# Softmax sums one tile ahead, last context from PSUM, three output tiles by accumulating DMA: an attention gate on eight cores

**Profiler page.** How to read it: one execution, slowest core, us unless ns; L and a number is a source line. 1 busy time by engine, 2 the same in 40 slices (tenths; PEclk the granted TensorE clock), 3 DMA queues, 4 the chain that set the end, 5 groups by cost and what they waited for, 6 DMA issues and landing times.

```text
span 450.3 us, 7140 instructions; the slowest of 8 cores (448.9 to 450.3 us)
## 1 busy us (share of the span) xinstructions
PE 413.3 (92%) x2282; PEld 213.7 (47%) x2282; DVE 368.7 (82%) x630; ACT 294.6 (65%) x634; POOL 141.8 (31%) x153
## 2 busy tenths in 40 slices
PE   5747789999999999999999999999999999999960
PEld 0214345544444545445454545455455456756640
DVE  3974996787988989999999999999787996357755
ACT  1617778877786886878768777756767875355301
POOL 4533445222222313223122122433344454223302
PEclk9979899999999999999999999999999999889995
DMA  8502113452534344354453453776997878435504
GB/s 225 160 4 47 32 29 59 76 89 51 91 68 75 65 77 74 68 95 70 70 95 67 75 93 57 131 128 115 257 159 130 143 126 153 84 61 95 95 9 186
DMA packets 22055, 42.57 MB, mean 95 GB/s; under 512 B 3136, under 2 KB 3200, under 8 KB 22016
## 3 DMA queue, kind: packets, MB, share of 16 engines
q0 software_dynamic: 18432, 33.56, 43.5%
q1 hardware_dynamic: 3584, 8.52, 5.8%
HBM read 6.42 MB, written 2.10 MB: 19 GB/s over the span
## 4 chain that ended last, share of the span: by engine, by line
PE 68%; DVE 17%; issue 7%; ACT 5%; DMA 2%; POOL 0%; DVEq 0%; ACTq 0%; SPq 0%
PE ps L911 30%; PE ps L942 30%; DVE cacc L731 3%; PE ps L924 2%; DVE weight L751 2%; ACT e_ring L540 2%; DVE keep L619 2%; DVE t_ring L711 2%; DVE stats L591 2%; PE ps L916 2%; PE ps L962 2%; DMA store<-xt 2%; DVE xl L633 1%; ACT store L516 1%; DVE store L847 1%
## 5 line engine op out<-in xcount | busy, mean ns | idle before, releaser
L421 POOL DMA_DIRECT2D zsum<-e_ring x128 | 110.7, 883 | 276.7 <-ACT e_ring L540 248.0
L711 DVE SCALAR_TENSOR_TENSOR t_ring<-ps,shift 128x512 f32<-128x512 f32 x128 | 87.4, 685 | 46.9 <-PE ps L911 22.1
L911 PE MATMUL ps<-xh 128*128 128x512 f16 (+3 forms) x288 | 106.5, 370 | 13.3 <-ACT store L516 7.2
L536 ACT ACTIVATE eh_ring<-t_ring 128x512 f16<-128x512 f32 x128 | 80.5, 629 | 41.3 <-DVE t_ring L711 29.0
L516 ACT ACTIVATE store<-ps,nbias 128x512 f32<-128x512 f32 x128 | 86.8, 680 | 30.8 <-DVE weight L751 28.9
L911 PE MATMUL ps<-xl,xh 128*128 128x512 f16 (+3 forms) x288 | 106.5, 370 | 0.0
L911 PE MATMUL ps<-xh,xl 128*128 128x512 f16 (+3 forms) x288 | 106.3, 370 | 0.0
L942 PE MATMUL ps<-eh_ring,xTh 128*128 128x512 f16 x256 | 97.7, 382 | 0.0
L942 PE MATMUL ps<-eh_ring,xTl 128*128 128x512 f16 x256 | 97.5, 381 | 0.0
L942 PE MATMUL ps<-el_ring,xTh 128*128 128x512 f16 x256 | 97.5, 381 | 0.0
L719 DVE TENSOR_TENSOR el_ring<-e_ring,eh_ring 128x512 f16<-128x512 f32 x128 | 87.7, 686 | 11.5 <-ACT e_ring L540 10.6
(11 more groups left out here) (95 smaller groups left out, 308.2 us busy)
## 6 DMA issues: line engine op xcount, KB each, us to landing
zsum<-e_ring POOLq DMA_DIRECT2D x128, 256.0 KB, 3.3
store<-xt SPq DMA_DIRECT2D x8, 512.0 KB, 9.7
store<-xq SPq DMA_DIRECT2D x4, 512.0 KB, 8.5
out<-store SPq DMA_DIRECT2D x6, 256.0 KB, 2.3
out<-store SPq DMA_DIRECT2D x1, 512.0 KB, 3.4
w1T<-w1t SPq DMA_DIRECT2D x1, 64.0 KB, 11.7
w2T<-w2t SPq DMA_DIRECT2D x1, 64.0 KB, 11.3
b1c<-b SPq DMA_DIRECT2D x1, 0.2 KB, 10.6
```

What stands on the lines that cost most here:

```text
L421: nc.gpsimd.dma_start(zsum[:, z_copy[v], cols(tile.blk)], e_ring[:, v % E_SLOTS, :], accum_op=ALU.add).then_inc(z_added[v % E_SLOTS], 16)
L536: nc.scalar.activation(eh_ring[:, v % RING, :], t_ring[:, v % EXPONENTS, :], ACT.Exp).then_inc(eh_done, 1)
L711: nc.vector.scalar_tensor_tensor(t_ring[:, tile.v % EXPONENTS, :], ps[:, tile.bank, :], float(2.0 ** (-2 * XS)), shift[:, cols(tile.blk)], ...
L911: last = nc.tensor.matmul(ps[:, slot, new:], a[:, k, m:m + P], c[:, k, n:n + BLK - new], start=(k == 0 and a is xh and c is xh), stop=(k = ...
```

**Old kernel.**

- time, median of 3 runs: 452.08 us (451.8 to 452.49)
- time of the profiled execution: 452.11 us
- its span, slowest core: 450.3 us (cores: 448.9 to 450.3)
- TensorE matmul busy: 413.3 us, 92%
- VectorE busy: 368.7 us, 82%
- ScalarE busy: 294.6 us, 65%
- GpSimd busy: 141.8 us, 31%
- granted TensorE clock, mean of the core: 0.967

**Reference program.**

```python
B, C, H, W = x.shape                      # 4, 256, 64, 64
mu = jnp.mean(x, axis=1, keepdims=True)
var = jnp.var(x, axis=1, keepdims=True)
x_norm = (x - mu) * jax.lax.rsqrt(var + EPS)
x_flat = x_norm.reshape(B, C, H * W)
correlation = jnp.einsum('bcn,bcm->bnm', x_flat, x_flat)
attn = jax.nn.softmax(correlation, axis=-1)
context = jnp.einsum('bcm,bnm->bcn', x_flat, attn).reshape(B, C, H, W)
s = jnp.mean(context + x, axis=(2, 3))
h = jax.nn.relu(s @ w1.T + b1)
cw = jax.nn.sigmoid(h @ w2.T + b2)
out = x + gamma * (context * cw[:, :, None, None])
```

**Change tried.** Sums: for own block `i`, `gather_sums` and `own_sums` come one tile earlier, `spread_sums` too, and `normalise_context` follows. For the last block the sums are gathered two tiles before the end; the final tile is not added to `zsum` by DMA, and its fp16 parts `eh` and `el` are multiplied with a column of constants straight into the same PSUM columns. The constant is 2^-14 in place of 2^-25, and the rest of the scale goes into the reciprocals.

Last context: the last block's reciprocals are copied from PSUM to SBUF by ScalarE (`z_wide`). The context that has been added up so far is normalised from `cacc`; the last four tiles' context is normalised out of PSUM, with channel sums of its own, and the gate's first product takes these as two more matmuls. The two parts are added by VectorE afterwards.

Output: VectorE makes five pieces, not six. For the other three, `x` is copied from device memory to `out` beforehand, ScalarE multiplies the context by the gate, and GpSimd issues DMAs that add the product onto `out`.

```diff
@@ -26,6 +26,7 @@
 XS = 6
 ES = 13
 ZS = ES + 12
+Z_DOWN = 14
 VAR_SAFE = 1e-3
 
 
@@ -158,6 +159,8 @@
 
     z_copy, z_prior, newest = {}, {}, {}
     for tile in by_v:
+        if tile.v == by_v[-1].v:
+            continue
         z_copy[tile.v] = tile.t % Z_COPIES
         z_prior[tile.v] = newest.get((tile.blk, z_copy[tile.v]))
         newest[tile.blk, z_copy[tile.v]] = tile.v
...
@@ -237,7 +241,7 @@
         xsum = sb("xsum", [P, CH], F32)
         osum = sb("osum", [P, CH], F32)
         base = sb("base", [P, CH], F32)
-        csum = sb("csum", [P, CH, QB], F32)
+        csum = sb("csum", [P, CH, QB + 1], F32)
         ctot = sb("ctot", [P, CH], F32)
         pool_in = sb("pool_in", [P, CH], F32)
         w1T = sb("w1T", [P, CH, R], F32)
...
@@ -335,7 +340,9 @@
         ez_done = sem("ez_done")
         y_ld = [sem(f"y_ld{j}") for j in range(QB)]
         y_done = sem("y_done")
-        y_pool = sem("y_pool")
+        filled = sem("filled")
+        y_added = sem("y_added")
+        cn_last = sem("cn_last")
         gated = sem("gated")
         y_out = sem("y_out")
 
@@ -354,6 +361,10 @@
             for s, value in waits:
                 eng.wait_ge(s, value)
             eng.sem_inc(passed, 1)
+
+        FILLED = [(QB - 2, 1), (QB - 1, 0), (QB - 1, 1)]
+        WHOLE = [(j, k) for j in range(QB) for k in range(CH) if (j, k) not in FILLED]
+        z_wide = e_ring[:, by_v[-1].v % E_SLOTS, :]
 
         def copies_by(tile):
 
@@ -377,18 +388,15 @@
             sp.dma_start(gam[:], gamma.rearrange("(a g) -> a g", a=1).broadcast_to([P, 1])).then_inc(par_in, 16)
 
             wait_apart(sp, (w_done, OTHERS))
-            for j in range(QB):
+            for j in range(QB - 1):
                 sp.dma_start(y[:, j], xq[j]).then_inc(y_ld[j], 16)
-
-            for j in [*range(QB - 2), QB - 1, QB - 2]:
-                if j == QB - 1:
-                    wait_apart(sp, (y_pool, CH))
-                    sp.dma_start(out[j], y[:, j]).then_inc(y_out, 16)
-                    continue
-                for k in range(CH):
-                    wait_apart(sp, (y_done, j * CH + k + 1))
-                    sp.dma_start(out[j][:, k], y[:, j, k]).then_inc(y_out, 16)
-            sp.wait_ge(y_out, 16 * (CH * (QB - 1) + 1))
+            for j, k in FILLED:
+                sp.dma_start(out[j][:, k], xq[j][:, k]).then_inc(filled, 16)
+
+            for n, (j, k) in enumerate(WHOLE):
+                wait_apart(sp, (y_done, n + 1))
+                sp.dma_start(out[j][:, k], y[:, j, k]).then_inc(y_out, 16)
+            sp.wait_ge(y_out, 16 * len(WHOLE))
 
         @block.gpsimd
         def _(pool):
@@ -396,8 +404,9 @@
             nc.gpsimd.memset(half[:], -0.5).then_inc(consts, 1)
             nc.gpsimd.memset(ones[:], 1.0).then_inc(consts, 1)
             nc.gpsimd.memset(ones16[:], 1.0).then_inc(consts, 1)
-            nc.gpsimd.memset(zones[:], float(2.0 ** -ZS)).then_inc(consts, 1)
-            pool.wait_ge(consts, 5)
+            nc.gpsimd.memset(zones[:], float(2.0 ** -Z_DOWN)).then_inc(consts, 1)
+            nc.gpsimd.memset(zones16[:], float(2.0 ** -Z_DOWN)).then_inc(consts, 1)
+            pool.wait_ge(consts, 6)
             nc.gpsimd.affine_select(out=identf[:], in_=identf[:], compare_op=ALU.not_equal, fill=1.0, base=0,
                                     pattern=[[-1, P]], channel_multiplier=1).then_inc(consts, 1)
 
@@ -431,18 +440,18 @@
             for tile in tiles[TURNED:]:
                 if tile.kind == "turn" and tile.t == CH - 1:
                     low_transposed(place[tile.row])
-                if tile.v is not None:
+                if tile.v in z_copy:
                     add_sums(tile)
 
-            wait_apart(pool, (y_ld[QB - 1], 16))
-            for k in range(CH):
-                wait_apart(pool, (gated, k + 1))
-                nc.gpsimd.tensor_tensor(y[:, QB - 1, k, :], y[:, QB - 1, k, :], weight[:, cols(k)], ALU.add
-                                        ).then_inc(y_pool, 1)
+            wait_apart(pool, (filled, 16 * len(FILLED)))
+            for n, (j, k) in enumerate(FILLED):
+                wait_apart(pool, (gated, n + 1))
+                nc.gpsimd.dma_start(out[j][:, k], weight[:, cols(n)], accum_op=ALU.add).then_inc(y_added, 16)
+            pool.wait_ge(y_added, 16 * len(FILLED))
 
         @block.scalar
         def _(act):
-            act.wait_ge(consts, 6)
+            act.wait_ge(consts, 7)
             nc.scalar.copy(identh[:], identf[:]).then_inc(par_done, 1)
 
             def normalise(i):
@@ -561,6 +570,9 @@
                 if tile.k == OWN0 + 2:
                     act.wait_ge(wcol_ps, 1)
                     nc.scalar.copy(w_pair[:, :, 0], ps[:, SIDE, W_COL:W_COL + NT]).then_inc(wh_done, 1)
+            act.wait_ge(zb_done, QB)
+            act.wait_ge(el_done, by_v[-1].v + 1)
+            nc.scalar.copy(z_wide, ps[:, side_bank(QB - 1), :]).then_inc(zw_done, 1)
             act.wait_ge(h_ps, 1)
             nc.scalar.activation(hid[:], ps[0:R, SIDE, H_COL:H_COL + 1], ACT.Relu, bias=b1c[:], scale=1.0 / N
                                  ).then_inc(hid_done, 1)
@@ -571,8 +583,9 @@
 
             act.wait_ge(gchain, 6)
             act.wait_ge(wl_cast, NB)
-            for k in range(CH):
-                nc.scalar.activation(weight[:, cols(k)], cacc[:, k, cols(QB - 1)], ACT.Copy, scale=gcw[:, k:k + 1]
+            act.wait_ge(cn_last, 1)
+            for n, (j, k) in enumerate(FILLED):
+                nc.scalar.activation(weight[:, cols(n)], cacc[:, k, cols(j)], ACT.Copy, scale=gcw[:, k:k + 1]
                                      ).then_inc(gated, 1)
 
         @block.vector
...
@@ -757,9 +770,10 @@
                 dve.wait_ge(zs_done, i + 1)
                 nc.vector.reciprocal(rz[:], ps[:, side_bank(i), 0:TPB]).then_inc(rchain, 1)
                 dve.wait_ge(rchain, 3 * i + 1)
-                nc.vector.tensor_copy(rz_pair[:, 0, :], rz[:]).then_inc(rchain, 1)
+                nc.vector.tensor_scalar(rz_pair[:, 0, :], rz[:], float(2.0 ** (ZS - Z_DOWN)), None, ALU.mult).then_inc(rchain, 1)
                 dve.wait_ge(rchain, 3 * i + 2)
-                nc.vector.tensor_tensor(rz_pair[:, 1, :], rz[:], rz_pair[:, 0, :], ALU.subtract).then_inc(rchain, 1)
+                nc.vector.scalar_tensor_tensor(rz_pair[:, 1, :], rz[:], float(2.0 ** (ZS - Z_DOWN)), rz_pair[:, 0, :],
+                                               ALU.mult, ALU.subtract).then_inc(rchain, 1)
                 dve.wait_ge(rchain, 3 * i + 3)
                 if i:
                     dve.wait_ge(zb_done, i)
@@ -770,12 +784,26 @@
             def normalise_context(i):
 
 
-                dve.wait_ge(zb_done, i + 1)
-                dve.wait_ge(acc_done, OWN_ACC0 + i + 1)
+                if i < QB - 1:
+                    dve.wait_ge(zb_done, i + 1)
+                    dve.wait_ge(acc_done, OWN_ACC0 + i + 1)
+                    by = ps[:, side_bank(i), :]
+                else:
+                    dve.wait_ge(zw_done, 1)
+                    dve.wait_ge(acc_done, OWN_ACC0)
+                    by = z_wide
                 for k in range(CH):
                     to = cacc[:, k, cols(i)]
-                    nc.vector.scalar_tensor_tensor(to, to, float(2.0 ** -(XS + ZS)), ps[:, side_bank(i), :], ALU.mult, ALU.mult,
+                    nc.vector.scalar_tensor_tensor(to, to, float(2.0 ** -(XS + ZS)), by, ALU.mult, ALU.mult,
                                                    accum_out=csum[:, k, i:i + 1]).then_inc(cn_done, 1)
+
+            def last_context():
+
+                dve.wait_ge(pv_done, by_v[-1].v + 1)
+                for k in range(CH):
+                    nc.vector.scalar_tensor_tensor(t_ring[:, k, :], ps[:, acc_bank(len(accs) - 1) + k, :], float(2.0 ** -(XS + ZS)),
+                                                   z_wide, ALU.mult, ALU.mult,
+                                                   accum_out=csum[:, k, QB:QB + 1]).then_inc(cn_done, 1)
 
             def low_weight(j):
                 dve.wait_ge(wh_cast, j + 1)
@@ -789,7 +817,7 @@
                 if waiting is not None:
                     low_part(waiting)
                 waiting = tile.v if tile is not None else None
-                if k - LAG - 1 in ends:
+                if k - LAG - 1 in ends and ends[k - LAG - 1] is not by_v[-1]:
                     add_context(ends[k - LAG - 1])
                 if tile is not None and tile.kind == "turn":
                     low_channels(tile)
@@ -819,19 +847,21 @@
                     nc.vector.scalar_tensor_tensor(base[:], osum[:], float(2.0 ** -XS), xsum[:], ALU.mult, ALU.add
                                                    ).then_inc(gchain, 1)
                 after = k - LAG - OWN0
-                if after > TPB and after % TPB == 1 and after // TPB <= QB - 1:
+                if after >= TPB and after % TPB == 0 and after // TPB <= QB - 1:
                     own_sums(after // TPB - 1)
```

(52 more changed lines are left out.)

**Outcome.** Slower: a run takes 0.76% more time than it did.

| | before | after |
|---|---|---|
| time, median | 452.28 us (451.8 to 452.58) | 455.81 us (454.91 to 456.2) |
| ratio to before, 95% interval | | 1.0076 (1.0057 to 1.0095) |
| profiled execution: time, span | | 454.91 us, 453.1 us |
| output begins, mean and latest of the 8 cores | 439.4, 440.2 us | 438.2, 439.1 us |
| from there to the end of the span, mean of the cores | 10.4 us | 13.8 us |

The change made the kernel slower by about 3.5 us. "Output begins" is the start of VectorE's first product with the channel gate; it is read off each core's trace.

The account below looks back on a forecast made before the run. TensorE was taken to pace the own-block stage, with a serial tail behind it that the change shortens. From 452.1 us, 0.5 for the front and 1.3 net for the output gave 450.3 us, range 448.8 to 452.3.

Parts of the forecast that it names:

- Landing of the adds: Output: three adding DMAs, each about 1.5 us of all 16 engines, issued about 440.5 to 443, land by 447 to 448.
- DMA engines as the limit: Output: together with the stores' traffic, the three adding transfers may make the DMA engines the limit; no size given.
- VectorE's part: Output: five products without GpSimd's adds take 4 to 5 us against 6.07 for six; VectorE ends 1.0 to 2.0 us earlier.
- The front: sums and last context, up to the gate: Tail before the gate: last gather ends near 431.3, gate starts about 436.9 instead of 437.3; gain about 0.5 us.
- The way to slower: Output: adds into device memory run one after another, over 3.3 us each, giving 453.1 us; slower had chance 0.13.

**Why the prediction was wrong.**

The prediction was 450.3 us, a gain of 1.8; the change cost 3.5 us.

The main cause is the three accumulating DMAs onto the output in device memory. Making them plain writes (which leaves x out of these pieces) and changing nothing else brought the time from 455.8 to 451.6 us; putting the new output alone on the kernel before brought it from 452.2 to 455.9.

Step by step:

- **Landing of the adds (this step failed).** The prediction took an adding transfer's price and landing time from the adds onto `zsum`, which lies in on-chip memory: about 1.5 us of all 16 DMA engines for each 256 KB, 3.3 us from issue to landing, so that three would land by 447 to 448. On the output they cost 2.13 us each and landed in a median of 9.0 us, the slowest in 10.8. With the same three adds sent into on-chip memory they cost 1.50 us each, as assumed, and the time was 453.9; but even there they landed in 6.2 us. So the price was right for on-chip memory and wrong for the output, and the landing time was wrong for both once three adds and five stores shared the engines. From the start of the output to the end of the span the cores took on average 9.7 us with plain writes, 11.6 with adds into on-chip memory and 13.8 with adds into device memory: adding costs about 1.9 us and its destination another 2.2. The plain writes also went in fewer packets (240 against 432 for the three), so the 1.9 holds that difference too.
- **DMA engines as the limit (named, not summed).** The prediction said that the engines may be the limit, but its sum went on as if each transfer ran by itself. Even with its own prices the total was 3 x 1.5 + 5 x 0.69 = 8.0 us against 5.6 before; measured were 10.9. The stores of VectorE's pieces were held up by the adds (landing in 8.3 us instead of 2.3, and in 4.4 beside plain writes), and the adds by the stores: with the stores taken away the adds landed in 5.7 us and the time was 453.0.
- **VectorE's part (right in direction, larger than forecast, and worth nothing here).** Five products without GpSimd's adds beside them were put at 4 to 5 us, against 6.07 for six before; they took 3.40. The 1.01 us per product before was an average: four of the six took 0.75 and the two beside GpSimd's adds 1.75. The last transfer was issued 5 us earlier than before, behind others that the engines were still working off. In the kernel before, VectorE and GpSimd paced the output: its DMA engines stand idle between transfers. The change moved the limit to the DMA engines.
- **The front: sums and last context, up to the gate (a gain on the mean core, nothing in the time).** A gain of 0.5 us up to the gate was forecast, with the last gather ending near 431.3; it ended by 429.9 on the slowest core. The output began 1.1 us earlier on average in the kernel after. With the new sums and last context and the old output it began 0.7 us earlier, but the time was 452.6 against 452.1 us, a ratio of 1.0004 (0.9991 to 1.0017). The metric is the slowest core. In the profile of that kernel two cores were granted half the clock (1.2 of 2.4 GHz) from about 431 to 434 us, right after a stretch of TensorE with the spread and one-column matmuls; from the last gather to the output they took 11.3 and 11.7 us where the other six took 10.2 to 10.4. The slower of them began its output at 440.5 us, where the latest core of the kernel before began at 440.2. In the one run where no core's mean clock was below 0.970 this kernel took 450.37 us. Six wide matmuls among the narrow ones left all eight cores at full clock in that stretch and the time at 452.7 us; why only some cores lose the clock stays open.
- **The way to slower.** It was named, adds worse in device memory than on `zsum`, and given 453.1 us. The destination was a right cause and the size 2.7 us too small, because it priced only the three adds in a row. The stores beside them were missing: without them the time was 453.0. The loss includes a longer tail: DMA traffic ends about 1.5 us before the span does, against 0.8 us before.

The rate of bytes is not what ran out. In the output stage of the kernel after, the slices from 444 us on in which the engines are 90% busy or more move 173 to 262 GB/s; with the plain writes of the kernel before such slices moved 341 to 463. The Trainium skill (DMA: Bandwidth & Descriptors, Rules for kernel authors) says that an accumulating transfer reads its destination and writes it later. The prices fit that, 0.75 us of all engines for a plain write from GpSimd, 1.50 for an add on chip and 2.13 for one in device memory, but no run here looks inside a transfer. The same page of the Trainium skill (Anatomy of one DMA — SWDGE (gpsimd) path) says that the final semaphore update, which must wait until the data is confirmed as written, can take surprisingly long especially when the target is HBM, the device memory. Here the span ends 1.5 us after the last traffic with the adds in device memory and 1.7 us after it with the adds on chip, so no run shows device memory to be the longer of the two.

**What to carry to other kernels.**

Take a DMA's price from rows with the same operation, the same memory at its far end and the same company on the engines; an add onto on-chip memory said too little about an add onto the output, 1.50 against 2.13 us. When a change frees a compute engine in a closing store phase, add up the DMA engine time of all transfers first: here 5.6 us became 10.9, and what was issued earlier only queued. And read a gain in the tail off the latest core, not off the mean.

**What the runs showed of the hardware that was not expected.**

- One 256 KB transfer took 0.75 us of all 16 DMA engines as a plain write from GpSimd's queue, 1.50 us as an add onto on-chip memory and 2.13 us as an add onto device memory, all three with stores beside them (the last 1.90 without). A plain store cost 0.69 us in the kernel before and 0.76 to 0.97 in these.
- VectorE's product took 1.75 us beside one of GpSimd's adds and 0.75 without: 6.07 us for six of which two were so slowed, 3.40 for five of which none was.
- While TensorE works without a pause, a stretch of about 3.2 us at half the clock can appear in the last 20 us of the kernel on some cores only (with the new sums and the old output 2 of 8 cores had 0.83 over 10 us, with the five stores left out 4 of 8), though another core ran the same matmuls at full clock. It cost the two cores of the first case 1.0 and 1.4 us, more than the 0.7 us by which the new sums and last context brought the output forward on average.
